# Expert routing in a fused attention and mixture-of-experts layer: sort-and-name instructions, sums across tiles on TensorE, and other places for the routing steps

## The chip, the cores and the metric

The kernel runs on one core of a Trainium2 chip. The metric is device time in microseconds (us) of one execution; lower is better. The engines are TensorE (PE in the profile, its weight loads PEld), VectorE (DVE), ScalarE (ACT), GpSimd (POOL) and SyncE (SP, which only issues transfers here).

## What is computed

x is 2 x 1024 rows of 256 numbers (2048 tokens). Cross-attention to 77 keys per batch with 16 heads comes first, then a feed-forward layer in which each token goes to two of eight experts:

```python
x = x + tanh(g_xattn[0]) * xattn(layernorm(x), ctx, ctx, Wq, bq, Wk, bk, Wv, bv, Wo, bo)
x = x + tanh(g_ffn[0]) * ffn(layernorm(x), Wg, W1, W2, W3)

def ffn(x, Wg, W1, W2, W3):           # E = 8, D = 256, H = 512
    logits = einsum('bsd,de->bse', x, Wg)
    top_vals, top_idx = top_k(logits, 2)
    weights = softmax(top_vals) spread over the 8 experts by top_idx
    for e in range(8):
        u, v = x @ W1[e], x @ W2[e]
        out = out + ((u * sigmoid(u) * v) @ W3[e]) * weights[..., e]
    return out
```

## The kernel before

**Two halves.** The 2048 tokens are 16 tiles of 128 rows. The first half of the program is a pipeline of attention steps t = 0 to 19. Step t computes scores of tile t, values of tile t-1, the output projection of tile t-2 (the residual row, L1145), the second layer norm of tile t-3 and the expert logits of the tile before. The second half is 39 expert tiles j = 0 to 38: rows sorted by expert are gathered 128 at a time from `sorted_rows` in DRAM, multiplied by W1 and W2 (u and v, in `score_banks`), gated, transposed, multiplied by W3 (y) and added into `accumulator` in DRAM.

**Every matrix of the experts is used in two parts**, a high one (`wh_sb`) and a low one (`wl_sb`, a view of `low_area`). The low part is a difference of a piece loaded a second time (`w_piece`, SP, L629) and the high part. VectorE makes two of three pieces in each of the steps 2 to 17 (L1164), GpSimd the third (L513) up to step 15.

**Routing in two groups.** Group 0 is tiles 0 to 7, group 1 tiles 8 to 15. For a group VectorE finds the two best experts of each token (`top`), TensorE counts tokens of the same expert in rows before (`rank_products`), VectorE turns this into row numbers (`copy_ranks`, `slots`) and softmax weights (`weights`), and `tables` names expert and first row of each expert tile. Then GpSimd scatters the rows to `sorted_rows`, two indirect transfers a tile (L487). The first nine expert tiles hold only rows of group 0, so they can run before group 1 is scattered.

**What sets the order.** Each engine runs its own program in order, written out by hand; semaphores join them. `SCHEDULE` is the list of steps ("A" attention, "E" expert tile, and routing entries), walked by every engine; `AHEAD` is the same list with step 18 earlier, for VectorE and GpSimd. `BEHIND_MAX` and `BEHIND_SUB` say which routing parts VectorE does in an attention step, after its row maxima or after its subtractions. `SCATTERS[t]` is how many tiles GpSimd scatters in step t, ahead of its layer norm work (`normalise_x1`, L466 to L475, which feeds TensorE's L907) and after all of it; in an expert step it scatters two tiles and then adds the y rows of the tile before (`add_rows`, L496).

**Waits that matter.** SyncE loads the first expert tile when all 16 transfers of group 0 have landed, and tile 9 when all of group 1 have. `add_rows` waits until the sum before it has landed. `y_sb` has two buffers, so ScalarE's evacuation of y (L742) waits for the sum two tiles back, and ScalarE's next `silu` stands behind it.

## Time and profile before

| what | us |
|---|---|
| median of 3 runs (lowest, highest) | 401.44 (400.44, 402.54) |
| the profiled execution | 401.95 |
| its span, first to last instruction | 400.2 |
| PE busy | 350.3 (88%) |
| DVE busy | 221.0 (55%) |
| POOL busy | 199.4 (50%) |
| ACT busy | 147.9 (37%) |

Times in rows of the trace are counted from the start of the span. Shares of busy time are means over two halves with different limits, so the stretches are looked at one by one. PEclk is the granted clock of TensorE: 1.00 is 2.4 GHz, 0.50 is 1.2 GHz.

### The profile page before, as it was taken

The numbers are of one execution on the slowest core, as the hardware profiler recorded it, in microseconds if no ns is written. First come the engines' busy times: TensorE is split into PE (matmuls) and PEld (weight loads), VectorE is DVE, ScalarE is ACT, GpSimd is POOL, SyncE is SP. The second block draws the span as 40 slices with busy tenths as digits, with TensorE's granted clock in tenths as the row PEclk, the third lists the DMA queues.
The fourth block names the chain that finished last, engine by engine and source line by source line (L and its number), as shares of the span: only waits on it lengthen the run. The fifth ranks groups of instructions, "written<-read, shape, count | busy, mean of one in ns | idle before, by whom it ended". The sixth has DMA issues, their size and how long they took to land.

```text
span 400.2 us, 8025 instructions
## 1 busy us (share of the span) xinstructions
PE 350.3 (88%) x2174; PEld 262.5 (66%) x2195; DVE 221.0 (55%) x589; ACT 147.9 (37%) x296; POOL 199.4 (50%) x284
## 2 busy tenths in 40 slices
PE   3799999999997987968899669999999999999940
PEld 3588889888886876844566446666666666666630
DVE  1876776767779777544768404444444444444420
ACT  1135455454444443222533214333433344334410
POOL 7836658568474678862177732333333333333330
PEclk9999999999998898557999959999999999999995
DMA  6915577583856465452257433333333333333226
GB/s 192 369 29 158 151 242 222 164 248 94 260 165 188 159 187 160 158 160 67 40 123 185 122 66 51 59 53 56 55 62 54 53 53 53 53 53 53 40 29 220
DMA packets 38819, 49.06 MB, mean 123 GB/s; under 512 B 4614, under 2 KB 29549, under 8 KB 38765
## 3 DMA queue, kind: packets, MB, share of 16 engines
q0 software_dynamic: 15728, 21.96, 25.6%
q1 hardware_dynamic: 22709, 26.75, 22.0%
q8 instruction: 11, 0.18, 0.2%
q10 hardware_dynamic: 360, 0.08, 0.1%
q14 instruction: 11, 0.09, 0.1%
HBM read 35.98 MB, written 14.90 MB: 127 GB/s over the span
## 4 chain that ended last, share of the span: by engine, by line
PE 53%; DMA 14%; POOL 12%; issue 7%; DVE 7%; SPq 3%; ACT 1%; POOLq 0%; DVEq 0%; ACTq 0%
PE score_banks L943 8%; PE score_banks L949 7%; PE score_banks L945 7%; POOL sorted_rows L487 7%; DMA wh_sb<-in_L_ffn_W_dram 4%; PE bank L943 4%; PE bank L945 4%; PE bank L949 4%; PE bank L918 3%; PE bank L968 3%; DMA accumulator<-probsT,ids 3%; PE score_banks L836 3%; PE bank L932 2%; DMA w_piece<-in_L_ffn_W_dram 2%; PE bank L801 2%
## 5 line engine op out<-in xcount | busy, mean ns | idle before, releaser
L496 POOL DMA_INDIRECT accumulator<-probsT,ids x39 | 61.0, 1565 | 123.2 <-ACT probsT L742 116.1
L1319 DVE TENSOR_TENSOR small_area<-bank,hTh 128x512 bf16<-128x512 f32 x39 | 27.0, 691 | 83.8 <-ACT hTh L733 83.8
L943 PE MATMUL score_banks<-wh_sb,xTh 128*128 x156 | 57.1, 448 | 1.3 <-DVE small_area L1307 1.2
L707 ACT COPY probsT<-bank 128x512 f32<-128x512 f32 (+1 forms) x50 | 28.7, 575 | 67.8 <-PE bank L901 51.7
L949 PE MATMUL score_banks<-wh_sb,small_area 128*128 x156 | 48.9, 394 | 0.0
L945 PE MATMUL score_banks<-low_area,xTh 128*128 x136 | 43.6, 390 | 1.6 <-issue 0.2
L918 PEld LDWEIGHTS bank<-vblock,probsT 128*128 128x128 f32 x320 | 43.5, 203 | 1.9 <-issue 0.3
L918 PE MATMUL bank<-vblock,probsT 128*128 128x34 f32 (+1 forms) x320 | 43.2, 278 | 0.1
L487 POOL DMA_INDIRECT sorted_rows<-rows,slot x32 | 33.1, 1035 | 12.9 <-issue 8.4
L742 ACT ACTIVATE probsT<-bank,weight 128x256 f32<-128x256 f32 x39 | 18.5, 475 | 53.9 <-DMA accumulator<-probsT,ids 21.2
L730 ACT ACTIVATE wqo_sb<-score_banks 128x512 f32<-128x512 f32 x39 | 23.4, 599 | 31.9 <-PE score_banks L949 31.8
L836 PE MATMUL score_banks<-low_area,small_area 128*128 128x462 f32 (+2 forms) x96 | 30.5, 455 | 1.2 <-DMA wg_sb<-in_L_ffn_Wg_dram 1.1
L722 ACT CAST xTh<-bank 128x256 fp32r<-128x256 f32 x39 | 14.6, 374 | 43.8 <-PE bank L932 41.9
L1325 DVE TENSOR_TENSOR probs<-wqo_sb,score_banks 128x512 f32<-128x512 f32 x39 | 26.8, 687 | 6.7 <-PE score_banks L949 4.0
L943 PE MATMUL bank<-wh_sb,hTh 128*128 x156 | 28.6, 306 | 2.1 <-ACT hTh L733 2.1
L1164 DVE TENSOR_TENSOR low_area<-w_piece,wh_sb 128x512 bf16<-128x512 f32 (+1 forms) x34 | 26.5, 779 | 6.5 <-DMA w_piece<-in_L_ffn_W_dram 4.3
L949 PEld LDWEIGHTS score_banks<-wh_sb,small_area 128*128 128x128 bf16 x156 | 15.5, 99 | 19.0 <-issue 1.1
L943 PEld LDWEIGHTS score_banks<-wh_sb,xTh 128*128 128x128 f32 x156 | 24.4, 194 | 4.4 <-issue 3.6
L901 PE MATMUL bank<-ident,probs 128*128 128x128 f32 x160 | 27.3, 287 | 0.0
L513 POOL TENSOR_TENSOR low_area<-w_piece,wh_sb 128x512 bf16<-128x512 f32 x14 | 18.4, 1316 | 17.1 <-DMA w_piece<-in_L_ffn_W_dram 13.8
L1131 DVE TENSOR_TENSOR probs<-score_banks,negmax 128x462 f32<-128x462 f32 x32 | 18.9, 634 | 14.1 <-PE bank L907 12.9
L968 PEld LDWEIGHTS bank<-ident,probs 128*128 128x128 f32 x156 | 19.5, 141 | 8.6 <-issue 0.5
(170 smaller groups left out, 653.0 us busy)
## 6 DMA issues: line engine op xcount, KB each, us to landing
w_piece<-in_L_ffn_W_dram SPq DMA_DIRECT2D x48, 256.0 KB, 3.8
wh_sb<-in_L_ffn_W_dram POOLq DMA_DIRECT2D x24, 512.0 KB, 5.7
probs<-sorted_rows SPq DMA_DIRECT2D x39, 130.0 KB, 2.1
accumulator<-rows SPq DMA_DIRECT2D x16, 128.0 KB, 1.9
rows<-in_x_dram SPq DMA_DIRECT2D x2, 896.0 KB, 8.0
sorted_rows<-w_piece SPq DMA_DIRECT2D x9, 130.0 KB
accumulator<-probsT,ids POOLq DMA_INDIRECT x39, 3.8
sorted_rows<-rows,slot POOLq DMA_INDIRECT x32, 3.6
```

The costliest lines, as they stand in the source:

```text
L487: pool.indirect_dma_start(out=xs, out_offset=bass.IndirectOffsetOnAxis(ap=slot[c][:, t:t + 1].bitcast(U32), axis=0), in_=rows[:, t, :], in ...
L496: pool.indirect_dma_start(out=acc, out_offset=bass.IndirectOffsetOnAxis(ap=ids[:, j:j + 1].bitcast(U32), axis=0), in_=y_sb[j % 2], in_offs ...
L707: act.copy(probsT[:, c0:c1, :].rearrange("p k n -> p (k n)"), bank_p[(3 * other + g) % 2][:, (c0 - 4 * g) * P:(c1 - 4 * g) * P]).then_inc( ...
L836: ins = pe.matmul(target[:, at:at + (h1 - h0) * KEYS], qT[:, m, :], kblock[:, parity, m, h0 - half0:h1 - half0, :].rearrange("p h k -> p ( ...
L901: ins = pe.transpose(target[:, (c % 4) * P:(c % 4 + 1) * P], probs[:, c * P:(c + 1) * P], ident[:, :])
L918: ins = pe.matmul(bank_pv[:, head0[c] * VW:(head0[c] + heads_in[c]) * VW], probsT[:, c, :], vblock[:, other, c, 0:heads_in[c], :].rearrang ...
L943: pe.matmul(psum, high[:, k, :], wh_sb[:, bass.ds(e, 1), c, n:n + width], start=k == 0, stop=False)
L945: pe.matmul(psum, upper(high[:, k, :]), wl_sb[:, bass.ds(e, 1), c, n:n + width], start=False, stop=False)
L949: ins = pe.matmul(psum, low[:, k, :], wh_upper[:, bass.ds(e, 1), c, n:n + width, 1], start=False, stop=k == chunks - 1)
L968: ins = pe.transpose(hT_psum[:, k * P:(k + 1) * P], h[:, k * P:(k + 1) * P], ident[:, :])
L1319: dve.tensor_tensor(hTl.rearrange("p k n -> p (k n)"), hT_psum, hTh.rearrange("p k n -> p (k n)").bitcast(F32), ALU.subtract).then_inc(hTl ...
L1325: dve.tensor_tensor(h, silu, v_psum, ALU.mult).then_inc(h_ready, 1)
```

## The change

- **Choice of experts.** Each tile's eight logits are sorted by one VectorE instruction (`max`) and named by another (`max_index`) in the step in which they arrive. `choose` then needs four instructions for a group; `top` took thirteen.
- **Sums across tiles.** `rank_products` gets 16 small matmuls for a group in place of two; they add up the counts of earlier tiles in PSUM. `place` (five to seven instructions) stands in place of `copy_ranks` and `slots` (a scan, copies and two rounds of products, 14 or 16 instructions with the no-op that signals).
- **Places, group 0.** `choose` after the subtractions of step 11; rank products at the head of step 12, before the scores; `place` and `weights` in step 12; `tables` in steps 13, 14 and 15. Before, `top` was in step 12, `slots` and `weights` in 13, `tables` in 15 and 16.
- **Scatters, group 0.** One tile in each of the steps 12 to 15, two in 16 and 17.
- **Places, group 1.** The last tile's transposes and logits (step 18) go into expert tile 0, around the v products; `choose` after tile 0, rank products inside tile 1 ahead of its v products, `place` and `weights` after tile 1, `tables` after tiles 2, 3 and 4. GpSimd may begin its scatters behind tile 1; before it was behind tile 2.
- VectorE's steps 6 to 11 are written out; they were a loop of two steps. On the other engines the loop is two steps shorter at the end.

```diff
-                + [("E", 0), ("A", TT + 2), ("A", TT + 3), ("top", 1, 0), ("E", 1), ("top", 1, 1), ("weights", 1), ("E", 2), ("ranks", 1), ("slots", 1, 0), ("slots", 1, 1), ("E", 3),
-                 ("E", 4), ("tables", 1, 0), ("E", 5), ("tables", 1, 1), ("E", 6), ("tables", 1, 2)]
+                + [("E", 0), ("A", TT + 2), ("A", TT + 3), ("choose", 1), ("E", 1), ("place", 1), ("weights", 1),
+                   ("E", 2), ("tables", 1, 0), ("E", 3), ("tables", 1, 1), ("E", 4), ("tables", 1, 2), ("E", 5), ("E", 6)]
...
-    BEHIND_MAX = {12: [("top", 0, 0)], 13: [("slots", 0, 0)], 15: [("tables", 0, 0)]}
-    SCATTERS = {13: (0, 1), 14: (0, 2), 15: (0, 1), 16: (1, 2), 17: (1, 0)}
+    BEHIND_MAX = {12: [("place", 0)]}
+    BEHIND_SUB = {11: [("choose", 0)], 12: [("weights", 0)], 13: [("tables", 0, 0)], 14: [("tables", 0, 1)], 15: [("tables", 0, 2)]}
+    SCATTERS = {12: (0, 1), 13: (0, 1), 14: (0, 1), 15: (0, 1), 16: (1, 1), 17: (1, 1)}
...
-                for a, w in ((0, before_b), (1, ones_b)):
-                    ins = pe.matmul(ranks_psum[:, a, 0:n, :], w[:, :], sel[:, 0:n, :].rearrange("p t e -> p (t e)"),
-                                    start=True, stop=True)
+                for s in range(n):
+                    pe.matmul(ranks_psum[g][:, s:n, :].rearrange("p t e -> p (t e)"), (before_b if s == 0 else ones_b)[:, :],
+                              sel[:, 0:n - s, :].rearrange("p t e -> p (t e)"), start=s == 0, stop=s == n - 1)
+                for t in range(n):
+                    ins = pe.matmul(counts_psum[g], ones_b[:, :], sel[:, t, :], start=t == 0, stop=t == n - 1)
...
+                if isinstance(j, int) and j == 0:
+                    transpose_group(TT + 2, 1, 2)
...
+            def sort_logits(u):
+                dve.wait_ge(pv_bank_read, u + 3)
+                dve.max(sorted_logits[:, u, :], logits[:, u, :]).then_inc(sorted_ready, 1)
+            def name_experts(u):
+                dve.wait_ge(sorted_ready, u + 1)
+                dve.max_index(sorted_experts[:, u, :], sorted_logits[:, u, :], logits[:, u, :]).then_inc(experts_ready, 1)
+            def choose(g):
+                dve.wait_ge(experts_ready, t1)
+                done(dve.tensor_copy(chosen[:, :, :], sorted_experts[:, t0:t1, 0:TOPK].rearrange("p t c -> p c t")))
+                done(dve.tensor_tensor(onehot[:, :, :, :].rearrange("p c t e -> p (c t) e"),
+                                       bcast(chosen[:, :, :].rearrange(flat), 2, E), bcast(expert_no[:, :], 1, TOPK * n), ALU.is_equal))
+                dve.tensor_tensor(sel[:, :, :], onehot[:, 0, :, :], onehot[:, 1, :, :], ALU.add).then_inc(sel_ready, 1)
+                dve.tensor_tensor(gap[:, :].unsqueeze(2), sorted_logits[:, t0:t1, 1:2], sorted_logits[:, t0:t1, 0:1],
+                                  ALU.subtract).then_inc(gap_ready, 1)
+            def place(g):
+                dve.wait_ge(ranks_in_psum, g + 1)
+                done(dve.tensor_tensor(position[:, :, :], ranks_psum[g], bcast(base[:, :], 1, n), ALU.add))
...
+                done(dve.tensor_tensor(scratch[:, :, :, :], bcast(position[:, :, :], 1, TOPK), onehot[:, :, :, :], ALU.mult))
+                done(dve.tensor_reduce(slot_f[:, :, :].unsqueeze(3), scratch[:, :, :, :], AX_X, ALU.add))
...
+                dve.tensor_copy(slot[:, :, t0:t1], slot_f[:, :, :]).then_inc(slots_ready, 1)
```

VectorE in attention step 12, before: the second half of the first best, the subtractions (L1131, L1134), the second best, `sel` for TensorE, then the residual row (L1145).

```order
L1179 TENSOR_TENSOR onehot<-scratch,key 128x64
L1181 SCALAR_TENSOR_TENSOR logits<-onehot,logits 128x64
L1131 TENSOR_TENSOR probs<-score_banks,negmax 128x462 x2
L1134 TENSOR_TENSOR probs<-bank,negmax 128x308
L1175 TENSOR_REDUCE best<-logits 128x8
L1176 TENSOR_TENSOR scratch<-logits,best 128x64
L1177 TENSOR_TENSOR scratch<-scratch,desc 128x64
L1178 TENSOR_REDUCE key<-scratch 128x8
L1179 TENSOR_TENSOR onehot<-scratch,key 128x64
L1184 TENSOR_TENSOR sel<-onehot 128x64
L1185 TENSOR_TENSOR gap<-best 128x8
L1145 SCALAR_TENSOR_TENSOR rows<-bank,tg,rows 128x256
```

The same place now (L1144 and L1147 are the subtractions, L1163 would follow as the residual row):

```order
L1188 MAX sorted_logits<-logits 128x8
L1218 TENSOR_TENSOR position<-bank,cap_base 128x64
L1220 COPY counts<-bank 128x8
L1223 TENSOR_TENSOR scratch<-position,onehot 128x128
L1224 TENSOR_REDUCE slot_f<-scratch 128x16
L1227 CAST slot<-slot_f 128x2x8
L1144 TENSOR_TENSOR probs<-score_banks,negmax 128x462 x2
L1147 TENSOR_TENSOR probs<-bank,negmax 128x308
L1193 MAX_INDEX sorted_experts<-sorted_logits,logits 128x8
L1235 TENSOR_SCALAR esum<-egap 128x8
L1236 RECIPROCAL p<-esum 128x8
```

The choice has left the step; the row numbers of group 0, which stood in step 13, are made here.

GpSimd in steps 16 to 18, as a difference (L466 to L475 is the layer norm of one tile, L487 a scatter, L559 the first instruction of step 18 there):

```order
 L470 TENSOR_SCALAR shift<-mv,rstd 128x1
 L475 TENSOR_SCALAR xg<-rows,rstd,shift 128x256
-L487 DMA sorted_rows<-rows,slot 17536x260 x6
+L487 DMA sorted_rows<-rows,slot 17536x260 x4
 L466 TENSOR_TENSOR var<-mv,eps 128x1
 L468 TENSOR_TENSOR rstd<-var,minus_half 128x1
 L470 TENSOR_SCALAR shift<-mv,rstd 128x1
 L475 TENSOR_SCALAR xg<-rows,rstd,shift 128x256
+L487 DMA sorted_rows<-rows,slot 17536x260 x2
 L559 MEMSET w_piece 128x260
 L561 IOTA w_piece 128x1
```

The last two scatters of group 0 moved behind the layer norm of tile 14.

VectorE behind expert tile 2, before (row numbers of group 1, twelve of its sixteen instructions):

```order
L1190 COPY ranks<-bank 128x128
L1199 COPY totals<-ranks 128x64
L1200 SCALAR_TENSOR_TENSOR upto<-scan_keep,totals 128x64
L1205 TENSOR_TENSOR counts<-upto,counts 128x8
L1206 TENSOR_TENSOR totals<-upto,totals 128x64
L1208 CAST counts_i<-counts 128x8
L1210 TENSOR_TENSOR totals<-totals,counts 128x64
L1211 TENSOR_TENSOR totals<-totals,cap_base 128x64
L1212 TENSOR_TENSOR logits<-ranks,totals 128x64
L1215 TENSOR_TENSOR scratch<-logits,onehot 128x64
L1216 TENSOR_REDUCE slot_f<-scratch 128x8
L1217 CAST slot<-slot_f 128x8
```

and behind expert tile 1 now:

```order
L1217 TENSOR_TENSOR first_free<-counts,cap_base 128x8
L1218 TENSOR_TENSOR position<-bank,first_free 128x64
L1222 TENSOR_TENSOR counts<-bank,counts 128x8
L1223 TENSOR_TENSOR scratch<-position,onehot 128x128
L1224 TENSOR_REDUCE slot_f<-scratch 128x16
L1226 CAST counts_i<-counts 128x8
L1227 CAST slot<-slot_f 128x2x8
L1235 TENSOR_SCALAR esum<-egap 128x8
L1236 RECIPROCAL p<-esum 128x8
```

The row numbers of group 1 stand one expert tile earlier and in seven instructions, with the softmax weights behind them.

## Rows read from the trace of the kernel before

**Rows 1.** Stretches: start:end, length, busy PE PEld DVE ACT POOL, PEclk, DMA, GB/s

```profile
99.40:117.00 17.60, 16.76 (x123) 14.77 (x122) 12.51 (x27) 8.33 (x16) 11.43 (x20) 1.00 0.64 194
117.00:128.20 11.20, 8.97 (x64) 7.91 (x64) 10.51 (x27) 4.28 (x9) 5.59 (x10) 0.94 0.76 224
128.20:139.10 10.90, 10.90 (x61) 9.11 (x61) 8.20 (x23) 3.56 (x8) 6.84 (x11) 0.75 0.43 132
139.10:149.70 10.60, 8.69 (x63) 7.40 (x62) 7.89 (x24) 4.78 (x9) 6.87 (x10) 1.00 0.73 213
149.70:161.40 11.70, 9.44 (x53) 7.91 (x52) 8.77 (x26) 3.17 (x5) 9.69 (x12) 0.83 0.48 148
161.40:172.70 11.30, 10.00 (x43) 9.14 (x43) 5.99 (x19) 2.13 (x4) 8.98 (x12) 0.50 0.55 167
172.70:180.10 7.40, 4.35 (x13) 2.72 (x13) 3.17 (x8) 2.23 (x4) 4.45 (x11) 0.50 0.47 157
226.90:242.60 15.70, 9.15 (x44) 6.07 (x44) 3.98 (x10) 2.66 (x6) 6.09 (x5) 0.67 0.37 70
```

**Rows 2.** Waits of VectorE for TensorE: us in total, times, longest.

```profile
DVE rows L1145 <- PE bank L885: 15.4, 13, 2.7
...
DVE probs L1131 <- PE bank L907: 12.9, 11, 2.0
```

**Rows 3.** Timeline of TensorE, steps 12 and 15: start, us, idle before and releaser.

```profile
127.28 0.24 PE L821 MATMUL bank<-sel,before_b 128*128 128x64 bf16 x1 [2.23 <-DVE sel L1184]
...
156.67 0.44 PE L907 MATMUL bank<-ident,xg 128*128 128x128 f32 x2 [2.15 <-POOL xg L475]
```

**Rows 4.** Timeline of VectorE, step 12.

```profile
125.91 1.31 DVE L1184 TENSOR_TENSOR sel<-onehot 128x64 bf16<-128x64 f32 x1
```

**Rows 5.** Groups by line, VectorE: busy us, mean ns of one, idle before.

```profile
L1179 DVE TENSOR_TENSOR onehot<-scratch,key 128x64 f32<-128x64 f32 x4 | 0.9, 230 | 0.1
```

**Rows 6.** The line of the rank products: ns least/median/most.

```profile
L821 PEld LDWEIGHTS bank<-sel,before_b x2: 96/100/105, 127.3 to 195.4; 128*128 128x128 bf16 x2
```

**Rows 7.** Timeline of GpSimd, steps 12 and 15 to 17.

```profile
125.88 1.26 POOL L513 TENSOR_TENSOR low_area<-w_piece,wh_sb 128x512 bf16<-128x512 f32 x1 [3.09 <-DMA w_piece<-in_L_ffn_W_dram]
...
154.73 0.20 POOL L466 TENSOR_TENSOR var<-mv,eps 128x1 f32<-128x1 f32 x1
...
156.57 1.28 POOL L513 TENSOR_TENSOR low_area<-w_piece,wh_sb 128x512 bf16<-128x512 f32 x1
...
172.62 0.96 POOL L487 DMA_INDIRECT sorted_rows<-rows,slot  x1 [0.30 <-issue]
```

**Rows 8.** Page, groups by line: the scatters.

```profile
L487 POOL DMA_INDIRECT sorted_rows<-rows,slot x32 | 33.1, 1035 | 12.9 <-issue 8.4
```

**Rows 9.** Page, DMA issues: count, KB each, median us to landing.

```profile
w_piece<-in_L_ffn_W_dram SPq DMA_DIRECT2D x48, 256.0 KB, 3.8
```

**Rows 10.** Timeline of SyncE, step 15: issues.

```profile
150.32 1.82 SPq L629 DMA_DIRECT2D w_piece<-in_L_ffn_W_dram  x3
```

**Rows 11.** Timeline of TensorE in the expert tiles.

```profile
180.09 0.66 PE L932 MATMUL bank<-ident,probs 128*128 128x128 f32 x2 [2.12 <-DMA probs<-sorted_rows]
...
223.61 0.72 PE L943 MATMUL score_banks<-wh_sb,xTh 128*128 x2
...
233.59 0.69 PE L932 MATMUL bank<-ident,probs 128*128 128x128 f32 x2 [6.55 <-DMA probs<-sorted_rows]
...
242.66 0.72 PE L943 MATMUL score_banks<-wh_sb,xTh 128*128 x2
```

**Rows 12.** Timeline of GpSimd in the expert tiles.

```profile
202.56 1.00 POOL L487 DMA_INDIRECT sorted_rows<-rows,slot  x1 [1.11 <-DVEq L1218]
...
209.57 0.99 POOL L487 DMA_INDIRECT sorted_rows<-rows,slot  x1 [0.30 <-issue]
...
221.92 1.59 POOL L496 DMA_INDIRECT accumulator<-probsT,ids  x1 [0.30 <-issue]
```

**Rows 13.** Timeline of ScalarE, expert tile 7.

```profile
225.82 0.47 ACT L742 ACTIVATE probsT<-bank,weight 128x256 f32<-128x256 f32 x1 [2.96 <-DMA accumulator<-probsT,ids]
```

More of the change, by code:

```diff
@@ L586, in _ @@
                         add_rows(t - 1)
-                if (what, *at) == ("slots", 1, 1):
+                if (what, *at) == ("weights", 1):
                     route_rows(1)
@@ L762, in _ @@
                     run_steps(act, expert_step, *at)
-                elif what == "top" and at[1] == TOPK - 1:
+                elif what == "choose":
                     softmax_exp(at[0])
@@ L974, in expert_step @@
                     rank_products(1)
+                if middle(j, 0, NT):
+                    products(v_psum, xTh, xTl, e, 2, v2_in_psum)
+                if isinstance(j, int) and j == 0:
+                    project_experts(TT + 2)
                 if middle(j, 0, NT - 1):
@@ L1329, in route @@
             def route(what, *at):
-                {"top": top, "slots": slots, "weights": weights, "tables": tables}[what](*at)
+                {"choose": choose, "place": place, "weights": weights, "tables": tables}[what](*at)
             for what, *at in AHEAD:
```

160 lines of the change are left out of this document (68 added, 92 removed).

## The prediction

> **What bounds the kernel now.** I read the chain that ended last first, then the stretches between the starts of two steps, then the timelines of the four engines at the places where the chain leaves TensorE. From step 12 on the chain is no longer TensorE's. It runs over VectorE's routing, then over GpSimd's scatters of group 0 up to the last one at 172.62, its landing and the load of tile 0; TensorE starts on the experts at 180.09 after waiting for that load [rows 7, 11]. Later it runs over the scatters of group 1, which begin at 202.56 when VectorE has their row numbers, and TensorE stands still for 6.55 us before tile 9 [rows 11, 12]. From tile 10 on (242.66) the expert tiles follow one another without loss, and the change touches nothing there. So only two numbers count: how much earlier tile 0 starts, and how much shorter the way from there to the u products of tile 10 gets, which is 242.66 - 180.09 = 62.6 us now [rows 11].
>
> What is lost in the stretches: steps 10 and 11 take 17.6 us at full clock, 8.8 each, with TensorE busy for 16.76 of it. Steps 12, 13 and 14 take 11.2, 10.9 and 10.6 us, step 15 takes 11.7, step 16 takes 11.3 and the rest up to tile 0 another 7.4 [rows 1]. TensorE waits 2.23 us for `sel` in step 12, and the granted clock of step 13 is 0.75; it waits 2.15 us for the layer norm behind GpSimd's scatters in step 15, and from there to tile 0 the clock is 0.50, 1.2 GHz [rows 1, 3]. The reader is to see that a wait of about 2 us here costs itself and then a slow stretch.
>
> **Attention steps: sorting.** MAX and MAX_INDEX stand in every step from 4 to 19. No row shows either. The nearest rows are the routing's own small instructions, 0.23 us with about 0.03 to the next [rows 5], so I take 0.25 each; the worst such row is `sel`, 1.31 us [rows 4]. MAX stands where VectorE waits for L907 on average 12.9 / 11 = 1.17 us, MAX_INDEX where it waits for L885 on average 15.4 / 13 = 1.18 us [rows 2]. Both fit, so steps 4 to 10 cost nothing; if a blocked instruction of 1.31 us fell there, 0.1 us of it would show.
>
> **Step 11** gets `choose` behind MAX_INDEX: five instructions, 1.25 us, in a slack of 1.18 us, with one of them probably blocked by GpSimd's splitting as `sel` was (1.31 us in place of 0.23, from 125.91 to 127.22, while GpSimd's L513 ran from 125.88 to 127.14) [rows 4, 5, 7]. I take +0.5 us; the bounds are 0 and 1.2. The Trainium skill (SBUF — State Buffer, section "SBUF: two separate sides") says that VectorE and GpSimd share a port pair that is an exclusive lock, held for the whole instruction; this pair of rows agrees with it, and by it each new instruction with two SBUF inputs can be held up in this way.
>
> **Step 12.** TensorE is nearly full in such a step, so the rank products at its head add their whole time. A weight load of the old ones takes 0.10 us [rows 6]; sixteen pairs cost 1.6 us if each load is paid and 0.4 us if they hide as the two old ones nearly did. I take 1.0. The Trainium skill (TensorE: Matmul & The Clock Gate, section "Back-to-back issue gap") gives about 81 ns for a pair of weight load and matmul at 128 columns in a sustained stream; by it sixteen would cost 1.3 us, an estimate, and my sum would be 0.6 us worse, 0.3 in each of two places. VectorE's `place` (five instructions, 1.25 us) stands in the slack of L907 behind MAX, `weights` (six, 1.4 us) in that of L885 behind MAX_INDEX: each runs over by a few tenths, hidden beside TensorE's own extra. `sel` is 0.5 us late at most and no longer makes TensorE stand still, so the slow clock in step 13 goes.
>
> **Steps 13 and 14.** `tables` takes seven instructions in 13 (1.75 us, +0.5 beyond the slack) and four in 14 (hidden). In step 13 GpSimd has its last three weight-load issues and one tile of scatters ahead of step 14's layer norm, so I put +1.0 us on step 14 for a wait at L907. Step 12 then starts at 117.5, steps 12 to 14 take 3 x 8.8 + 1.0 + 0.5 + 1.0 = 28.9 us, and step 15 starts at 146.4; now it starts at 149.7 [rows 1].
>
> **To tile 0.** GpSimd sets this, since everything else of steps 15 to 18 is done sooner. Its splitting of step 15 waits for a weight piece. SyncE issues the three pieces right behind step 14's residual row, at 150.32 now, 0.6 us after step 15 has begun, in 1.82 us; they land 3.8 us later, and the split takes 1.28 [rows 7, 9, 10]: 146.4 + 0.6 + 1.8 + 3.8 + 1.3 = 153.9. From there GpSimd is never idle: tiles 3 to 7, ten scatters of 1.04 + 0.29 = 1.33 us (8.4 us of issue over 29 gaps) [rows 8], and two layer norms of 156.57 - 154.73 = 1.84 us [rows 7], so the last scatter starts at 153.9 + 9 x 1.33 + 3.7 = 169.6. Now it starts at 172.62 and tile 0 at 180.09, 7.5 us later, in which the transfer lands and tile 0 is loaded [rows 7, 11]. So tile 0 starts at 177.1: **3.0 us sooner**. The bounds: nothing, if GpSimd is held up as now; 7 us, if steps 12 to 15 run at 8.8 and the last landing is faster.
>
> **Tiles 0 to 9, counted from the start of tile 0.** TensorE has then been idle for some 8 us and begins at the slow clock, as it does today (0.50 in the stretch ahead [rows 1]). The logits of the last tile now lie ahead of the transposes for tile 1 and their copy is hidden behind the v products; I give tile 0 +1.2 us for this and for slow products. u of tile 1 then starts at 8.7. VectorE's copy, MAX, MAX_INDEX and three of `choose` give `sel` at 10.2, when u is done: no wait. With 1.0 us for sixteen matmuls, the v products end at 13.0, VectorE has gated them and made the next low x at 14.8, `place` takes seven instructions (1.75 us), `weights` six (1.35): row numbers and weights at **17.9**. Before it was 202.56 - 180.09 = 22.5 [rows 11, 12]. ScalarE's exponential and its two table loads move from before tile 2's silu to before tile 1's; what that costs TensorE there it no longer costs one tile later. `weights` and `tables` delay VectorE ahead of tiles 2 to 5, which leaves the later tiles 1.4 us behind, u of tile 8 at 223.61 - 180.09 + 1.4 = 44.9 [rows 11].
>
> From the first scatter to TensorE's start on tile 9 it is 233.59 - 202.56 = 31.0 us, all GpSimd's own [rows 11, 12]: 17.9 + 31.0 = 48.9, while the v products of tile 8 end at 44.9 + 3.4 = 48.3. The stall of 6.55 us shrinks to 0.6. **Next late are the sums of y.** They stand in GpSimd's queue behind four scatters each, a round of 209.57 - 202.56 = 7.0 us against 4.8 for a tile. The sum of tile 4 stands behind the fourth round now, not between the third and the fourth: 17.9 + 3 x 7.05 + 5.2 = 44.3; it lands 225.82 - 221.92 = 3.9 us later [rows 12, 13], at 48.2, and ScalarE holds y of tile 6 until then, with silu of tile 8 and the copy of h of tile 7 behind it (0.5 + 0.6 + 0.6): TensorE can go on at 49.9 instead of 48.5. With y of tile 7 (1.4) and the rest, u of tile 9 is at 51.8 and u of tile 10 at 56.7. Before: 62.6. **5.9 us**, of which the slow clock behind the stall (0.67 over the stretch [rows 1]) is a part. Bounds: 2 us if the wait for the sum is long enough for the clock to fall, 8 us if GpSimd's rounds are ready sooner.
>
> **Sum.** 3.0 + 5.9 = 8.9 us off the profiled execution's 401.95: 393.0. That execution is 0.5 us over the median of the three runs shown, 401.44; against the median it is 392.5. Forecast: **392.5**, its own range 389 to 395.5.
>
> **Rivals.**
> 1. *GpSimd is held up as before.* Scatters, layer norm and splitting are one queue, and scatters stand ahead of the norm in steps 13 to 17; a wait of 2 us at L907 lowers the clock as at 156.67, and tile 0 starts at 180 after all. For it: GpSimd has 9.7 us of work in a step-15 stretch of 11.7 [rows 1]. Against: one tile a step, not two. Time: 401.4 - 5.9 = 395.5.
> 2. *The sums of y take the place of the stall.* ScalarE's wait grows to over 2 us on TensorE and the clock falls: u of tile 10 some 3 us later, 395. It also stands for row numbers that come later than 17.9. Against: 1.4 us is the wait worked out, and each us of it shifts the other way if tile 1 comes sooner.
> 3. *More is won.* Steps 12 to 15 at 8.8 us and a faster landing, 7 us at tile 0, and 7 us behind it: 387.5.
> 4. *Slower than before: the lock.* MAX and MAX_INDEX meet GpSimd's instructions in the twelve steps 4 to 15. It decides if it eats the 8.9 us, 0.7 us a step: both together must take over 1.17 + 1.18 + 0.7 = 3.1 us, 1.5 each. If each takes 2 us (4.0 for both), twelve steps lose 1.65 us each, 19.8 in all: 392.5 + 19.8 = 412. Against: the longest small VectorE row is 1.31 us, and `sel` met the split in one step, not in all.
>
> **How the numbers follow.** Forecast 0.55, rival 1 0.17, rival 2 0.12, rival 3 0.11, rival 4 0.05. The likeliest is 392.5. For eight in ten the range goes from 387 (leaves out half of rival 3) to 396.5 (takes in rivals 1 and 2 but for their tails, and leaves out rival 4). A measurement of this kernel can tell about 0.5% from no change, here 2 us: faster 0.92, within it 0.03, slower 0.05.
>
> **What would show it.** Right: no idle time before the rank products in step 12 and a clock of 1.00 in step 13; step 15 starts near 146 and the last scatter of group 0 near 170; tile 0 near 177; the first scatter of group 1 18 us behind it; the stall before tile 9 under 2 us; u of tile 10 57 us behind tile 0. Wrong: MAX or MAX_INDEX over 1.2 us each; TensorE waiting 2 us for the layer norm in steps 13 to 15; over 1.6 us for sixteen rank products; the clock at 0.5 in tiles 7 to 9; ScalarE's wait for the sum of tile 4 over 4 us.

## The result and the profile after

| | before | changed |
|---|---|---|
| median of 20 runs beside each other, us | 403.48 | 399.95 |
| lowest, highest | 398.95, 412.05 | 393.14, 409.82 |
| profiled execution (its span) | 401.95 (400.2) | 393.14 (391.2) |

The ratio is 0.987 with an interval of 0.983 to 0.992; executions more than 1.5% above the fastest of their kernel are left out of all ratios here and of the stage table below, while medians are over all. The forecast was 392.5, with a range to 396.5. The profiled execution fits the forecast to 0.6 us, by luck as it turned out, and the median misses it by 7.5, so the profile alone would have told the wrong story. When the same kernel was timed a second time, the ratio was 0.999 (0.994 to 1.004).

The stretches of the profiled execution, cut as in [rows 1], with the same columns (the last one is tiles 8 to 10):

```profile
97.70:114.40 16.70, 16.70 (x122) 14.84 (x122) 13.00 (x36) 8.29 (x17) 11.61 (x20) 1.00 0.73 205
114.40:123.10 8.70, 8.70 (x78) 7.77 (x77) 8.07 (x28) 4.13 (x9) 4.76 (x9) 1.00 0.97 286
123.10:133.60 10.50, 8.61 (x62) 7.31 (x61) 7.80 (x19) 4.26 (x8) 8.90 (x12) 1.00 0.39 116
133.60:143.60 10.00, 8.70 (x63) 7.40 (x62) 8.00 (x27) 4.26 (x8) 6.55 (x11) 1.00 0.96 277
143.60:155.20 11.60, 8.39 (x56) 6.77 (x55) 8.91 (x24) 3.94 (x6) 9.69 (x11) 1.00 0.40 136
155.20:164.80 9.60, 8.77 (x38) 8.32 (x38) 4.16 (x13) 1.54 (x3) 6.83 (x9) 0.55 0.50 172
164.80:175.00 10.20, 4.21 (x12) 2.84 (x12) 4.84 (x17) 2.23 (x4) 6.90 (x13) 0.50 0.42 126
218.00:229.00 11.00, 10.19 (x59) 6.37 (x60) 4.31 (x13) 3.42 (x9) 4.77 (x4) 1.00 0.39 73
```

Step 12 takes 8.7 us instead of 11.2, the clock of step 13 is 1.00 instead of 0.75, and the clock around tile 9 is 1.00 instead of 0.67. But the stretch ahead of tile 0 is 10.2 us long with TensorE busy for 4.21. The timeline of TensorE (start, us, idle before and releaser), answering [rows 3, 11]:

```profile
129.96 0.44 PE L915 MATMUL bank<-ident,xg 128*128 128x128 f32 x2 [1.40 <-POOL xg L475]
150.12 0.44 PE L915 MATMUL bank<-ident,xg 128*128 128x128 f32 x2 [1.57 <-POOL xg L475]
155.90 0.54 PE L858 MATMUL bank<-ident,small_area 128*128 128x128 f32 x2 [1.68 <-DVE small_area L1117]
175.03 0.66 PE L940 MATMUL bank<-ident,probs 128*128 128x128 f32 x2 [4.33 <-DMA probs<-sorted_rows]
218.25 0.75 PE L951 MATMUL bank<-wh_sb,hTh 128*128 x4 [1.96 <-ACT hTh L735]
223.18 0.38 PE L940 MATMUL bank<-ident,probs 128*128 128x128 f32 x2
230.93 0.73 PE L951 MATMUL score_banks<-wh_sb,xTh 128*128 x2 [0.21 <-issue]
```

The wait for `sel` is gone, and so is the 6.55 us stall before tile 9 (223.18 has no wait). For the layer norm it waits 1.40 us in step 13, which is new, and 1.57 in step 15 (2.15 before); ahead of tile 0 it waits 4.33 us (2.12 before). New is also 1.96 us for the copy of h, which stands behind ScalarE's wait for a sum of y. The new instructions, groups by line (busy us, mean ns of one | idle before):

```profile
L1188 DVE MAX8 sorted_logits<-logits 128x8 f32<-128x8 f32 x16 | 2.6, 161 | 0.1
L1193 DVE FIND_INDEX8 sorted_experts<-sorted_logits,logits 128x8 uint32<-128x8 f32 x16 | 2.6, 159 | 0.0
L1193 DVE MATCH_VALUE_LOAD sorted_experts<-sorted_logits,logits 128x8 f32 x16 | 1.3, 84 | 0.1
```

**What bounds it now.** The chain that ended last, shares by engine and by line, in the page after:

```profile
DMA 41%; PE 29%; issue 10%; POOL 9%; DVE 5%; SPq 3%; ACT 1%; POOLq 1%; DVEq 0%; ACTq 0%
DMA accumulator<-probsT,ids 34%; PE bank L926 7%; POOL sorted_rows L487 5%; PE score_banks L843 5%; DMA w_piece<-in_L_ffn_W_dram 3%; PE bank L909 3%; PE bank L893 3%; PE bank L804 3%; POOL accumulator L496 2%; DMA wg_sb<-in_L_ffn_Wg_dram 2%
```

Before, TensorE had 53% of it and no sum of y was among its first eight lines; now the sums have 34%. The page's line of the sums says the same (busy, mean ns | GpSimd's idle time before them, and what ended most of it), before and after:

```profile
L496 POOL DMA_INDIRECT accumulator<-probsT,ids x39 | 61.0, 1565 | 123.2 <-ACT probsT L742 116.1
```
```profile
L496 POOL DMA_INDIRECT accumulator<-probsT,ids x39 | 60.7, 1557 | 120.7 <-DMA accumulator<-probsT,ids 92.2
```

Before, a sum waited mostly for its y; now it waits mostly for the sum ahead of it to land. GpSimd's queue in the expert tiles (answering [rows 12]) and the start of the last expert tile, after:

```profile
192.18 1.01 POOL L487 DMA_INDIRECT sorted_rows<-rows,slot  x1 [0.30 <-issue]
...
199.19 1.01 POOL L487 DMA_INDIRECT sorted_rows<-rows,slot  x1 [0.31 <-issue]
...
218.51 1.60 POOL L496 DMA_INDIRECT accumulator<-probsT,ids  x1 [0.30 <-issue]
...
245.61 1.55 POOL L496 DMA_INDIRECT accumulator<-probsT,ids  x1 [2.96 <-DMA accumulator<-probsT,ids]
...
361.26 1.55 POOL L496 DMA_INDIRECT accumulator<-probsT,ids  x1 [3.09 <-DMA accumulator<-probsT,ids]
...
379.08 1.55 POOL L496 DMA_INDIRECT accumulator<-probsT,ids  x1 [2.81 <-DMA accumulator<-probsT,ids]
```
```profile
364.28 0.38 PE L940 MATMUL bank<-ident,probs 128*128 128x128 f32 x2
```

and before, the sum of tile 10, the start of the last expert tile and the last sum:

```profile
253.54 1.55 POOL L496 DMA_INDIRECT accumulator<-probsT,ids  x1 [2.97 <-ACT probsT L742]
...
376.09 0.38 PE L932 MATMUL bank<-ident,probs 128*128 128x128 f32 x2
...
387.75 1.55 POOL L496 DMA_INDIRECT accumulator<-probsT,ids  x1 [2.98 <-DMA accumulator<-probsT,ids]
```

The last sum starts 14.8 us behind the last tile (379.08 - 364.28), where it was 11.7: 3.1 us of what the tiles won are handed back at the end. From 218.51 on 34 sums follow one another in 4.72 us each (160.6 / 34), while a tile takes TensorE 4.83; but this mean hides three parts. The six sums up to tile 10 (245.61) come every 4.5 us and work off some of the backlog that the scatters leave. The next 24, up to tile 34 (361.26), come every 4.82 us, as the tiles do, and work off nothing: they start 15.9 to 16.8 us behind the start of their tile, where before the change it was 12.3 to 12.7 (tile 10: 245.61 - 228.95 now, 253.54 - 241.16 before). The last four come every 4.5 us again. Why the sums keep to the tiles' pace in between, though they can follow faster, is not shown.

### The profile page after: what moved, and what is told of

It is laid out like the page before. It is cut to its first block, busy times and chain, and to the rows that moved or that the text cites. A ratio compares the mean times of both kernels' runs of the same rounds, so it can differ in the third digit from the quotient of the medians.

```text
span 391.2 us, 8037 instructions
## 1 busy us (share of the span) xinstructions
PE 345.5 (88%) x2222; PEld 258.7 (66%) x2223; DVE 214.8 (55%) x603; ACT 147.3 (38%) x296; POOL 199.4 (51%) x282
## 3 DMA queue, kind: packets, MB, share of 16 engines
q0 software_dynamic: 15728, 21.96, 25.3%
## 4 chain that ended last, share of the span: by engine, by line
DMA 41%; PE 29%; issue 10%; POOL 9%; DVE 5%; SPq 3%; ACT 1%; POOLq 1%; DVEq 0%; ACTq 0%
DMA accumulator<-probsT,ids 34%; PE bank L926 7%; POOL sorted_rows L487 5%; PE score_banks L843 5%; DMA w_piece<-in_L_ffn_W_dram 3%; PE bank L909 3%; PE bank L893 3%; PE bank L804 3%; POOL accumulator L496 2%; DMA wg_sb<-in_L_ffn_Wg_dram 2%; PE bank L843 1%; PE bank L814 1%; PE bank L885 1%; PE bank L915 1%; DVE low_area L1182 1%
## 5 line engine op out<-in xcount | busy, mean ns | idle before, releaser
L953 PE MATMUL score_banks<-low_area,xTh 128*128 x156 | 47.9, 389 | 0.0
L487 POOL DMA_INDIRECT sorted_rows<-rows,slot x32 | 33.3, 1040 | 9.1 <-issue 9.1
L513 POOL TENSOR_TENSOR low_area<-w_piece,wh_sb 128x512 bf16<-128x512 f32 x14 | 19.1, 1363 | 22.0 <-DMA wh_sb<-in_L_ffn_W_dram 12.0
L843 PE MATMUL score_banks<-low_area,small_area 128*128 128x462 f32 (+2 forms) x96 | 28.8, 436 | 0.9 <-DMA wg_sb<-in_L_ffn_Wg_dram 0.9
L1144 DVE TENSOR_TENSOR probs<-score_banks,negmax 128x462 f32<-128x462 f32 x32 | 18.9, 634 | 18.3 <-PE bank L915 17.1
L1182 DVE TENSOR_TENSOR low_area<-w_piece,wh_sb 128x512 bf16<-128x512 f32 x34 | 25.6, 753 | 4.2 <-DMA w_piece<-in_L_ffn_W_dram 3.7
L951 PEld LDWEIGHTS score_banks<-wh_sb,xTh 128*128 128x128 f32 x156 | 24.1, 192 | 5.4 <-issue 4.6
L909 PE MATMUL bank<-ident,probs 128*128 128x128 f32 x160 | 26.4, 280 | 0.4 <-ACT probs L713 0.4
```

Of the source, the lines that this page charges most:

```text
L487: pool.indirect_dma_start(out=xs, out_offset=bass.IndirectOffsetOnAxis(ap=slot[:, c, t:t + 1].bitcast(U32), axis=0), in_=rows[:, t, :], in ...
L843: ins = pe.matmul(target[:, at:at + (h1 - h0) * KEYS], qT[:, m, :], kblock[:, parity, m, h0 - half0:h1 - half0, :].rearrange("p h k -> p ( ...
L909: ins = pe.transpose(target[:, (c % 4) * P:(c % 4 + 1) * P], probs[:, c * P:(c + 1) * P], ident[:, :])
L951: pe.matmul(psum, high[:, k, :], wh_sb[:, bass.ds(e, 1), c, n:n + width], start=k == 0, stop=False)
L953: pe.matmul(psum, upper(high[:, k, :]), wl_sb[:, bass.ds(e, 1), c, n:n + width], start=False, stop=False)
L1182: dve.tensor_tensor(wl_sb[:, at, 3 * parity + k, :], w_piece[:, k, :].unsqueeze(1), wh_sb[:, at, 3 * parity + k, :].bitcast(F32), ALU.subt ...
```

## The experiments

Stage lengths of the traces, from starts of TensorE's groups: the scores of steps 4 and 11, the transposes of x for tiles 0, 10 and 38, the end of the span. The traces of after_start, before_warm, g0_later, g1_later and burst_warm are not in the table. The median of the kernel before lies between 403.5 and 406.3 us beside the different groups of kernels, so kernels are compared by their ratios to it first.

| kernel | step 4 at | 4 to 11 | 11 to tile 0 | tile 0 to 10 | 10 to 38 | 38 to end |
|---|---|---|---|---|---|---|
| before | 47.65 | 60.07 | 72.37 | 61.07 | 134.93 | 24.1 |
| before_start | 47.31 | 60.34 | 71.33 | 60.22 | 134.98 | 24.2 |
| changed | 47.61 | 58.45 | 68.97 | 53.92 | 135.33 | 26.9 |
| again (changed) | 51.39 | 58.90 | 69.08 | 55.30 | 135.08 | 27.9 |
| after_warm | 47.84 | 58.81 | 69.56 | 54.18 | 135.24 | 27.6 |
| after_start_short | 47.26 | 59.15 | 71.42 | 54.11 | 135.13 | 24.6 |
| both_later | 48.08 | 59.49 | 68.36 | 59.94 | 135.10 | 24.2 |
| g0_later_three | 47.60 | 58.99 | 68.35 | 58.96 | 135.04 | 25.3 |
| g0_later_warm | 48.77 | 59.10 | 69.32 | 54.76 | 135.41 | 29.2 |
| g0_later_split | 47.46 | 59.48 | 71.06 | 55.17 | 135.60 | 27.9 |
| after_start_burst | 52.85 | 59.46 | 67.72 | 54.32 | 135.56 | 27.7 |
| burst_three | 47.84 | 59.17 | 67.59 | 59.78 | 134.93 | 24.9 |

**1. Undo parts.** The changed kernel again; one group's routing put back; both put back, so that only the instructions and the place of the last logits are new.

```diff
# g1_later
-                + [("E", 0), ("A", TT + 2), ("A", TT + 3), ("choose", 1), ("E", 1), ("place", 1), ("weights", 1),
+                + [("E", 0), ("A", TT + 2), ("A", TT + 3), ("E", 1), ("choose", 1), ("E", 2), ("place", 1), ("weights", 1),
-    RANK_EXPERT_STEP = 1
+    RANK_EXPERT_STEP = 2
# g0_later
-    BEHIND_SUB = {11: [("choose", 0)], 12: [("weights", 0)], 13: [("tables", 0, 0)], 14: [("tables", 0, 1)], 15: [("tables", 0, 2)]}
-    SCATTERS = {12: (0, 1), 13: (0, 1), 14: (0, 1), 15: (0, 1), 16: (1, 1), 17: (1, 1)}
-    RANK_STEP = 12
+    BEHIND_SUB = {12: [("choose", 0)], 13: [("weights", 0)], 15: [("tables", 0, 1)], 16: [("tables", 0, 2)]}
+    SCATTERS = {13: (0, 1), 14: (0, 2), 15: (0, 1), 16: (1, 2), 17: (1, 0)}
+    RANK_STEP = 13
# both_later: both edits
```

> The changed kernel once more, nothing altered. Two theories of why its executions lie 393 to 410 us although one of them shows the whole saving of 9 us. Theory A, the clock: TensorE still waits five to seven times for 1.4 to 4.3 us (layer norm in steps 13 and 15, values in step 16, tile 0, copy of h before tile 8), each near the length at which the clock fell before; whether it falls differs from one execution to the next. Then time and mean granted clock go together, about 4 us for 0.01 of mean clock over a span of 400 us (half-speed time t costs t/2 and lowers the mean by t/800), and the trace shows more stretches at 0.5 than the one I have. Theory B, the transfers: landing times of weight pieces and scatters differ; then the times differ at an equal clock, and tile 0 starts late without slow stretches.

> Routing of group 1 put back by one expert tile (choice after tile 1, rank products in tile 2, row numbers and weights after tile 2, tables after tiles 4, 5, 6); group 0 and the new instructions stay. My prediction: row numbers 5 us later, the wait before tile 9 is back to about 5 us with a slow stretch behind it, so 5 to 6 us over the changed kernel and 3 us under the kernel before. If the clock alone decides (theory A in its strong form): 1 to 3 us over the changed kernel, since most executions lose their time in other stretches.

> Routing of group 0 put back to the old steps (choice behind the subtractions of step 12, rank products at the head of step 13, row numbers and weights in 13, tables in 15 and 16, old scatters); group 1 as in the changed kernel. My prediction: tile 0 about 3 us later than in the changed kernel, so 3 us over it and 6 us under the kernel before. If the scatters two to a step and not the routing itself make TensorE wait: the wait of about 2 us for the layer norm in step 15 is back, and the clock is 0.5 from there to tile 0.

> Both groups at their old places, the new instructions and the last logits inside tile 0 stay. If the placing is what counts: within 1 us of the kernel before. If fewer VectorE instructions by themselves count: 2 to 4 us under it. The last logits inside tile 0 alone should be worth under 1 us.

| kernel | median, us | ratio to before (interval) |
|---|---|---|
| again | 401.99 | 0.999 (0.994 to 1.004) |
| g1_later | 405.01 | 0.995 (0.990 to 1.001) |
| g0_later | 396.37 | 0.985 (0.980 to 0.989) |
| both_later | 400.53 | 0.987 (0.982 to 0.993) |

Putting group 1 back costs 3 to 5 us in the medians, but the ratios do not bear that out: 0.987 against 0.985 with group 0 late, and 0.995 against 0.987 and 0.999 with group 0 early. In the stages, both_later loses 5.6 us up to tile 10 against the changed kernel and wins 3.3 of them back at the end. Putting group 0 back gains 1 to 6 us by the ratios (0.985 against 0.987 and 0.999; 0.987 against 0.995), though most of their intervals overlap. So the moved group 0, to which the forecast gave 3 us, seems to lose some. The shorter routing at its old places (both_later) takes 3 to 4 us off the way from step 11 to tile 0: 68.36 against 72.37 and 71.33. This stage ends before the moved logits come, so they have no part in it.

**2. The start, and the sums.** The repeat lost 3.8 us of its time before step 4, where the change does nothing. Stretches of `again` (columns as in [rows 1]):

```profile
14.00:16.00 2.00, 0.65 (x6) 0.45 (x5) 2.00 (x7) 0.72 (x3) 1.47 (x3) 1.00 1.10 350
16.00:18.00 2.00, 0.63 (x1) 0.50 (x2) 0.70 (x8) 0.00 (x0) 1.09 (x2) 0.50 1.25 394
18.00:20.00 2.00, 2.00 (x5) 1.19 (x4) 0.00 (x0) 0.00 (x0) 1.64 (x5) 0.50 1.41 373
20.00:22.00 2.00, 2.00 (x7) 1.37 (x5) 0.04 (x1) 0.00 (x0) 1.31 (x2) 0.50 0.83 174
22.00:24.00 2.00, 2.00 (x16) 2.00 (x15) 1.97 (x3) 0.00 (x0) 0.00 (x0) 0.79 0.04 10
```

TensorE runs at 1.2 GHz there behind a wait of 2.72 us for Wg; the profiled execution of the first measurement kept 1.00. So the wait for Wo and Wg was moved to step 1 in both kernels; two more variants carry that edit too.

```diff
# before_start, after_start
-            pe.wait_ge(wo_loaded, 32)
             pe.wait_ge(blocks_ready, 2 * B)
...
                 if isinstance(t, int) and t == 1:
                     pe.wait_ge(blocks_ready, 3 * B)
+                    pe.wait_ge(wo_loaded, 32)
# after_start_burst: also
-... 16: (1, 1), 17: (1, 1)}
+... 16: (1, 2), 17: (1, 0)}
# after_start_short: after_start, sums of tiles 5 to 8 with
-out_offset=...(ap=ids[:, j:j + 1]...), in_=y_sb[j % 2]
+out_offset=...(ap=ids[0:8, j:j + 1]...), in_=y_sb[j % 2][0:8]
```

> The kernel before, with one edit: TensorE's wait for the loads of Wo and Wg stands in step 1 instead of ahead of step 0. Theory S (the start is a lottery): in the traces so far TensorE waits 0.87 to 2.72 us for Wg ahead of the scores of step 0, and where that wait is long (2.72 and 1.94 us) a stretch at clock 0.5 follows: step 4 starts at 47.6 us in three traces and at 51.4, 53.2 and 54.7 us in three others. Without the wait every execution has the good start: step 4 by 47.6 us, and the median falls by 2 to 5 us from the 404.8 us of the kernel before (ratio 0.988 to 0.995). Rival R: the executions differ for reasons elsewhere (the waits of steps 13 to 17, transfers): ratio 1.00 within 0.004, and another wait takes the place of this one.

> The changed kernel with the same edit of the start (the wait for Wo and Wg in step 1). Theory S: what hides the forecast 9 us in the medians is the start; with it gone for both, this kernel is 7 to 9.5 us faster than the kernel before with the same edit, as the two profiled executions with a like start were (401.95 and 393.14): a median of 392 to 395 us. Rival R: the median stays near the 400 to 402 us of the changed kernel, and the difference to the kernel before with the same edit is the 4 to 5 us of the medians.

> after_start with the last scatters of group 0 in one burst: of steps 16 and 17, (1,1) and (1,1) become (1,2) and (1,0) tiles. In the changed kernel the last scatter starts 62.9 us after the scores of step 11, since it stands behind the xg of step 17, which waits 1.50 us for VectorE; with group 0's routing at its old place it started at 61.1 and 61.3 us. Theory B (moving group 0's routing forward won nothing because these last scatters were moved back behind step 17): the last scatter starts 3 to 4 us sooner, the 4.2 to 4.3 us wait ahead of tile 0 falls to 0 to 1.5 us, and the median is 2 to 4 us under after_start. Rival: TensorE then waits longer for the xg of step 17, which stands behind four scatters of 1.27 us instead of two, and tile 0 starts where it did: within 1 us of after_start.

> after_start with the sums of y of tiles 5 to 8 cut to 8 of their 128 rows (that part of the result is left out); all waits stand as they were. Theory Y (the sums of y, each waiting for the one before to land, are the bound from tile 1 on: 5 steps of 7.1 us with four scatters between two sums, then 4.7 us each, while a tile of TensorE takes 4.83): the backlog is worked off by tile 10, and the end comes 24.2 us after the start of the last tile, as before the change, instead of 26.9 to 27.9 us: 2.5 to 4 us under after_start. Rival: the later end has another cause, and the four short sums change nothing: within 1 us of after_start.

before_start: 401.58 us, ratio 0.999 (0.993 to 1.005). after_start: 401.93, 0.994 (0.989 to 1.000). after_start_burst: 398.50, 0.984 (0.974 to 0.994). after_start_short: 396.44, 0.983 (0.973 to 0.993).

My theory S fell in this form: after_start came to 401.93 us, not 392 to 395, and without the wait for Wg the start was still slow in after_start_burst (step 4 at 52.85), behind a wait of 0.87 us for ScalarE, which the good starts have too. Theory Y held: with four short sums the end comes 24.6 us after the last tile instead of 26.9 to 27.9, the sums of tiles 10 to 34 start 12.3 to 12.9 us behind their tiles, as before the change, and in the chain that ended last of this kernel the sums are no longer among the first lines:

```profile
PE 59%; POOL 13%; DMA 11%; issue 6%; DVE 5%; ACT 1%; SPq 1%; POOLq 1%; ACTq 0%; DVEq 0%
```

The median fell by 5.5 us, more than these 3 us explain; the rest may be the spread of six executions, which is not shown. The burst gave 3.4 us in the median, as theory B said, though the wait ahead of tile 0 fell to 2.59 us only, not to 1.5 or less, and step 11 to tile 0 by 1.3 to 3.7 us: tile 0 follows the last scatter of a burst of six after 7.3 to 7.7 us, and the last of two after 6.0.

**3. A busy start, and three scatters between two sums.**

```diff
# before_warm, after_warm: the edit of _start, and
+            def fill(n, where):
+                for i in range(n):
+                    pe.matmul(where[:, 0:D], wk_sb[:, 0, 0:P], wv_sb[:, 0, :], start=True, stop=True)
+            fill(3, scores_last)
             transpose_xn(0, 0)
             pe.wait_ge(wq_loaded, 16)
+            fill(2, scores_last)
             project_q(0, 0)
+            fill(3, scores_last)
...
+                if isinstance(t, int) and t == 0:
+                    fill(1, bank_o)
# g0_later_three, burst_three: g0_later, or the changed kernel with the burst, and in an expert step
-... else 2)    # tiles, two scatters each
+... else 3)    # scatters
```

> The kernel before with the wait for Wo and Wg in step 1 and nine more matmuls of 256 columns (into banks that are free; their result is not read) where TensorE stands idle between 12 and 21 us. Of ten traces so far five have clock 1.00 at the start and begin step 4 at 47.3 to 48.1 us, and five have stretches at 0.5 between 16 and 36 us and begin it at 51.4 to 54.7 us, whatever the kernel and whether or not TensorE waits for Wg. Theory W (the idle gaps of 0.4 to 1 us at the start let the clock fall in some executions): step 4 begins at 47 to 49 us, and the median falls 1 to 4 us under the 404 to 406 us of the kernel before. Rival L (the clock at the start does not depend on these gaps): median as the kernel before with the earlier wait moved, 401.6 us, or up to 2 us above it for the nine matmuls.

> The changed kernel with the same two edits of the start. Theory W: a median of 394 to 398 us, 5 to 8 us under before_warm. Rival L: 400 to 403 us as after_start (401.9), and what is lost of the forecast in the medians is lost elsewhere, in the stretch from step 11 to tile 0: 69.0, 69.1, 71.4 and 73.5 us long in four traces of this order against 71.3 and 72.4 in the two of the kernel before.

> The changed kernel with group 0's routing and scatters at their old steps, group 1's as changed, and three scatters instead of four between two sums of y. With four a step of this chain takes 7.1 us, with three it should take 1.27 us less, 5.8 us; the last scatter of group 1 starts about 2 us later, and six sums are issued by then, not five. Theory Y (the chain of the sums sets the end): the end comes 24.2 to 25.5 us after the start of the last tile instead of 27.6, tile 9 may wait up to 2 us, and the median is 1 to 3 us under the 396.4 us of the same kernel with four. Rival: the later rows of group 1 hold up tile 9 by as much: 396 to 398 us.

> The changed kernel with the last scatters of group 0 in one burst and three scatters of group 1 between two sums. If moving group 0's routing forward is worth something once its last scatters are not behind step 17: 1 to 3 us under g0_later_three (step 11 to tile 0 in 65 to 67 us instead of 68.4). If the early scatters only bring waits for xg and a slow clock: as g0_later_three or up to 3 us above it.

before_warm: 401.72 us, 0.998 (0.992 to 1.005). after_warm: 398.42, 0.991 (0.985 to 0.998). g0_later_three: 397.48, 0.988 (0.982 to 0.995). burst_three: 396.69, 0.988 (0.980 to 0.995).

With the fill all four traces of such kernels (two here, two below) keep clock 1.00 through the start; without it 5 of 13 did not. That fits theory W, but four traces are few, and the cause stays open. Between the two filled kernels the medians are 3.3 us apart (2.8 by the ratios), so the start is not what hides the forecast's 9 us. With three scatters between sums the end is 25.3 and 24.9 us long, as theory Y has it, but the rival is right as well: tile 9 now waits. In g0_later_three:

```profile
226.61 0.69 PE L940 MATMUL bank<-ident,probs 128*128 128x128 f32 x2 [5.09 <-DMA probs<-sorted_rows]
```

I had allowed 2 us for that wait. One queue carries both, and what the sums gain, tile 9 pays. These two runs do not test theory Y cleanly: the sum of tile 8 starts 20.3 and 20.6 us behind its tile, as with four scatters (20.7), and only the stall ahead of tile 9 lets the sums catch up, as in the kernel before.

**4. Which part of moving group 0 costs.** Late routing with the change's scatter places; and the filled start with group 0 late, and with the burst.

```diff
# g0_later_split: g0_later with
-... 16: (1, 2), 17: (1, 0)}
+... 16: (1, 1), 17: (1, 1)}
# g0_later_warm: g0_later and fill; burst_warm: after_warm with (1, 2) and (1, 0)
```

> The changed kernel with group 0's routing at its old steps (as in the run with group 0 alone put back) and its last scatters placed as the change places them: one tile before and one behind the xg of steps 16 and 17, (1,1) and (1,1), in place of (1,2) and (1,0). From the scores of step 11 to tile 0 took 68.4 us in all three traces with the old places and 69.0 to 73.5 us (mean 70.9) in six with the change's. Theory B (the place of the last scatters alone does it: behind the xg of step 17 they wait for VectorE's statistics of that step, and so for a TensorE that runs slowly there): 70 to 72 us here, the last scatter 63 us or more behind step 11 instead of 61.1, and a median 2 to 3 us above the 396.4 us of the same kernel with the old places. Rival (the early steps of the routing do it, through the waits for xg in steps 12 to 15): 68.4 us, within 1 us of 396.4.

> Group 0 at its old steps and scatters, group 1 as changed, and TensorE kept busy at the start as in the two kernels with nine more matmuls. If the start is what lengthens the slowest executions and nothing else: no execution above 400 us, and a median of 394 to 396.5 us, 2 to 4 us under the changed kernel with that start (398.4). If group 0's place is worth nothing in the median: 398 us.

> The changed kernel with that start and with its last scatters in one burst, (1,2) and (1,0) tiles in steps 16 and 17; nothing else differs from the changed kernel with that start (398.4 us, 69.6 us from step 11 to tile 0). Theory B: 67.5 to 68 us to tile 0 as in the two other kernels with the burst, so a median of 395.5 to 397 us, and 0.5 to 1 us better than group 0 at its old steps. Rival: the earlier routing of group 0 still costs, and it stays at 398 us.

g0_later_split: 401.00 us, 0.994 (0.988 to 0.999). g0_later_warm: 396.29, 0.985 (0.979 to 0.991). burst_warm: 395.28, 0.981 (0.975 to 0.987).

Three pairs of kernels differ in the place of the last scatters alone: g0_later_split and g0_later (0.994 against 0.985), after_start and after_start_burst (0.994, 0.984), after_warm and burst_warm (0.991, 0.981). It costs 3.5 to 4.2 us in each, though the two intervals overlap in every pair. From step 11 to tile 0 the trace of g0_later_split takes 71.06 us, as theory B said (70 to 72), against 68.35 in g0_later_three. GpSimd's timeline in g0_later_split:

```profile
164.61 0.96 POOL L487 DMA_INDIRECT sorted_rows<-rows,slot  x1 [0.30 <-issue]
...
168.07 0.19 POOL L466 TENSOR_TENSOR var<-mv,eps 128x1 f32<-128x1 f32 x1 [2.50 <-DVE mv L1114]
169.38 0.55 POOL L475 TENSOR_SCALAR xg<-rows,rstd,shift 128x256 f32<-128x256 f32 x1
170.10 1.32 POOL L487 DMA_INDIRECT sorted_rows<-rows,slot  x1 [0.17 <-issue]
171.72 1.31 POOL L487 DMA_INDIRECT sorted_rows<-rows,slot  x1 [0.30 <-issue]
```

and with (1,2) and (1,0), in g0_later_three, which is the same kernel up to tile 0:

```profile
159.27 0.55 POOL L475 TENSOR_SCALAR xg<-rows,rstd,shift 128x256 f32<-128x256 f32 x1
159.99 1.54 POOL L487 DMA_INDIRECT sorted_rows<-rows,slot  x1 [0.17 <-issue]
...
167.21 0.96 POOL L487 DMA_INDIRECT sorted_rows<-rows,slot  x1 [0.30 <-issue]
168.20 0.20 POOL L466 TENSOR_TENSOR var<-mv,eps 128x1 f32<-128x1 f32 x1
```

The last two scatters stand behind a layer norm that waits 2.50 us for VectorE's `mv`, made from TensorE's product in the same step, at the slow clock. In a burst ahead of it they depend on nothing late. With the burst, early routing is as good as late routing or a little better (burst_warm 395.28, g0_later_warm 396.29; their intervals overlap). burst_warm is the fastest of all kernels tried, 3.1 us under after_warm by its median; its only trace, of its longest execution (399.7 us), does not show the 67.5 to 68 us expected from step 11 to tile 0 but 71.3, with waits of 2.62 and 3.51 us for the layer norm.

## Why the prediction was wrong, step by step

- **Sorting: right in kind, too dear.** 0.16 us for the sort and 0.08 + 0.16 for the names, where I took 0.25 each, and all of it hidden. Nothing in the sorts speaks for the lock: sixteen have a mean of 161 ns. The Trainium skill (SBUF — State Buffer, section "SBUF: two separate sides") says a VectorE instruction with at most one SBUF input, outside the two-port modes, does not contend with GpSimd; the sorts agree with it. In step 11 one instruction of `choose` was held, as I had thought likely: it took 0.59 us, and 0.17 for group 1, and ended (113.55) as GpSimd's L513 did (112.24 + 1.27 = 113.51). My +0.5 us for that step did not come all the same; step 11 took 8.34 us.

```profile
112.96 0.59 DVE L1202 CAST chosen<-sorted_experts 128x16 f32<-128x16 uint32 x1
...
183.52 0.17 DVE L1202 CAST chosen<-sorted_experts 128x16 f32<-128x16 uint32 x1
```

- **Steps 12 to 14: the sum right, its parts not.** They took 29.25 us (28.9), but step 12 was 1.1 us shorter than I had it and step 13, with the wait of 1.40 us that I had put on step 14, 1.2 longer; that these cancel is luck. The wait for `sel` and the slow step 13 are gone. Step 15 starts at 143.65, not 146.4; 1.7 us of the difference are there at step 11 already, from a part of the program that I had at no gain. There steps 7 and 9 took 9.1 us each in the profiled execution before and 8.28 after. VectorE's loop of two steps is written out in the changed kernel, which may be the cause; no run separates it.
- **The chain of scatters: the start right, one sentence wrong.** The last scatter starts at 169.00 (169.6) and tile 0 at 175.03 (177.1). But "from there GpSimd is never idle" fails: ahead of the last two scatters it waits 1.50 us for `mv`, and 2.50 in g0_later_split. By the stage table the changed order takes 69.8 us from step 11 to tile 0 (mean of 68.97, 69.08, 69.56 and 71.42) against 71.9 before (two traces): 2.1 us, with 1.4 more from steps 4 to 11. So 3.0 us for tile 0 was near, but for another reason: the shorter routing at the old places brings 3.2 us (68.36, 68.35 and 69.32, mean 68.7), and the move as a whole gives 1.1 of them back. With the last scatters in one burst the early routing takes 67.7 (two traces), so it is their place that costs. The wait and the last scatter, after:

```profile
165.19 0.19 POOL L466 TENSOR_TENSOR var<-mv,eps 128x1 f32<-128x1 f32 x1 [1.50 <-DVE mv L1114]
...
169.00 1.31 POOL L487 DMA_INDIRECT sorted_rows<-rows,slot  x1 [0.30 <-issue]
```

- **Tiles 0 to 9: right.** u of tile 1 came 8.2 us after tile 0 (8.7), the first scatter of group 1 17.15 (17.9), the stall before tile 9 went, and u of tile 10 came at 55.9 (56.7). The gain by the stage table is 6.3 us (60.65 to 54.38) where I had 5.9; one of the four traces has the four short sums, and without it the gain is 6.2. ScalarE's wait for a sum was 4.64 us, over the 4 that I had named as a sign of being wrong:

```profile
216.57 0.47 ACT L744 ACTIVATE probsT<-bank,weight 128x256 f32<-128x256 f32 x1 [4.64 <-DMA accumulator<-probsT,ids]
```

- **The step that failed** is the first paragraph's "From tile 10 on (242.66) the expert tiles follow one another without loss, and the change touches nothing there." I followed TensorE to tile 10 and stopped. The sums of y, which I had named as next late, stay late to the end: 27.5 us from the last tile's start (26.9, 27.9, 27.6) instead of 24.2, **3.3 us given back**, and with the sums cut short 24.6. Before, the stall ahead of tile 9 had let the sums catch up: the sum of tile 8 started 21.7 us behind its tile and that of tile 10 12.4; now it is 20.7 and 16.7. That is rival 2's mechanism, but without its slow clock (1.00 in 218 to 229) and at another place.
- **The sum.** -1.4 (steps 4 to 11) - 2.1 - 6.3 + 0.2 + 3.3 = -6.3 us by the stage table, which leaves the start out, against -8.9. Whole executions give less: by the ratios -0.5 and -5.2 us in the two measurements, -2.8 between the filled kernels. That the profiled execution's 8.8 us came out like the forecast was luck: its own steps 4 to 11 and tiles 0 to 10 were the best of the four traces and its end the least late, and a gain in steps 4 to 11 that I had not forecast stood in for the loss at the end that I had not forecast either.
- **The basis** moved as well: the 401.44 us of three runs became 403.5 to 406.3 us where the kernel before was timed beside these. With that and the 3.3 us, the forecast would have read about 398, where 399.95 was measured.
- **Open** is why the two measurements of the changed kernel are 1.2% apart. The slow start is a part (3.8 us in the repeat's trace), but the intervals of the ratios do not meet.

## What to carry to other kernels

Follow every queue that a gain moves to the end of the program, not only the engine that waits: a stall that is taken away may have been the time in which another queue caught up, and a backlog may then stay as it is for the rest of the program, here for 24 tiles at 15.9 to 16.8 us. In a queue that many share, put work that is ready ahead of work that waits for a late producer; here the place of two scatters was worth 3.5 to 4.2 us by three pairs of ratios (2.7 in the stage, by the traces of one pair). And take the stage lengths from several traces before believing that one of them bears out a sum.
